# Patch embedding of a ViT tower: from 16 fp32 matmul calls per image on 96 partitions to 36 fp16 ones on 128, with the image loaded as eight column-shifted copies

## The chip, the cores and the metric

The kernel is one program on one core of one Trainium2 chip. The engines are called by the profile's names: PE is the matmul engine (PEld its weight loads), DVE the vector engine, ACT the scalar engine, POOL the GpSimd engine, SP the engine whose queue issues most DMAs. The metric is device time in microseconds (us); lower is better. Of several runs the median counts.

## What is computed

64 images of 3 x 224 x 224 go through a patch embedding, one attention layer and one mixture-of-experts layer. The change touches the first line alone.

```python
# x (64, 3, 224, 224), W (192, 768), b (192,): patches of 16 x 16
# xu = x.reshape(B, C, Hp, p, Wp, p).transpose(0, 1, 2, 4, 3, 5).reshape(B, 196, 768)
# (plain reshape after this transpose: the patch rows mix channels and positions)
h = einsum('bnd,hd->bnh', patches, W) + b          # 64 x 196 x 192, K = 768
h = h + attention(layernorm(h), ...)               # 12 heads, causal, scores against itself
h = h + moe(layernorm(h), ...)                     # 8 experts, top 2, capacity
```

## The kernel before

All tensors are fp32 in DRAM. A matmul that has to be exact enough is done with fp16 high and low parts (high = fp16 of x, low = fp16 of x - high, three products); the patch embedding alone is done in fp32.

The program has three stretches. In the **prologue** the weights are turned by PE, a table `wte` of 38 MB is streamed in 28 pieces over SP's queue and summed by DVE (`wpart`), and the first images are loaded. In the **attention stretch** `over_steps` runs 66 steps, one image further each; two of them (par 0 and 1) are the body of a loop (`Fori`), so that every second step ends with a branch back. In the **expert stretch** (from about 3060 us) the expert weights are applied; the change doesn't touch it.

A step has 12 slots (`s`), one per attention head, and each engine has its own instruction list in slot order; only semaphores tie them together. A slot of PE is: the turning of the softmax of head `s-4` (`turn`, L594), in even slots the sum over V (L607 to L617), the scores of head `s` (L585), in odd slots the projection (`project`, L630, 18 matmuls of 128 x 192 fp16), and a piece of the patch embedding (`tok`, L567). `tok` of an image is cut into 11 pieces, by the lists `TOK_SLOTS` and `TOK_STEPS`: in slots 5 to 11 of one step and 0 to 3 of the next. After the last piece `tok_done` is raised, and DVE adds the bias in slot 4 (`hbuf`, L1054).

DVE takes the row maxima (L971), the low parts of the scaled queries (L981, L984), the low part of the turned softmax (L992), in even slots the low part of the V sums (L1152, L1155), and in slots 4 to 11 the layer norms. ACT makes the high parts (L813, L820, L838), the exponentials (L832) and, in slots 3 to 11, the nine copies `align` (L793) that put an image from the loaded layout `ximg` into the token layout `xtok`. The first of the nine waits for `tok_done` of the image before, since `xtok` has two buffers:

```python
if n == 0:
    sc.wait_ge(x_in, 96 * (at.t + 1))
    wait(sc, tok_done, at.t - 1)
```

POOL scales the exponentials (L1265, one head per slot), does the tiny steps of the layer norms (in slots 6 and 7), copies `xn` (slot 8, `dup_done`, on which PE's turning of `xn` in slot 9 waits, and after it ACT's copy `xT`) and issues the scatter of the routed rows into `BUF` (slot 10).

SP loads the image three steps ahead (`load_x(at.shift(3))`) at the start of each step: 6 DMAs of 189 KB, each in rows of 864 bytes (216 columns): two copies of the image, shifted by 8 columns, on 96 partitions. In the steps -1, 0 and 1 SP also clears `BUF` with 64 DMAs (`empty_slots`), issued behind the `load_x` of the same step, 22, 22 and 20 of them. POOL waits for all of them at the end of step 1:

```python
if isinstance(at.t, int) and at.t == 1 and s == 11:
    wait_first(po, empty_out, 16 * CHUNKS)
```

Of the kernel before, what the change touches and what calls it, by code (L numbers as in the profile page):

```python
# [76 lines left out]
def build(nc, x, tok_W, tok_b, ln_w, W_qk, W_o, wte, gate_w, w13, w2, norm_w, out):  # L77
    ctx = ExitStack()
    with ctx:
# [275 lines left out]
        def _(sp):  # L355
            def load_x(at):

                wait_first(sp, x_al, 9 * at.t)  # L360
# [1021 lines left out]
```

## Time and profile before

| | |
|---|---|
| median of 3 runs | 4126.47 us (4112.99 to 4135.45) |
| profiled execution, first to last instruction | 4116.2 us (the page gives no other time for it) |
| PE, PEld, DVE, ACT, POOL busy | 88%, 76%, 73%, 66%, 56% |
| mean granted TensorE clock | 0.955 |
| DMA | 246.45 MB in 209031 packets |
| chain that ended last, by engine | PE 36%, DVE 29%, issue 17%, POOL 9%, ACT 5% |

The shares are over the whole span; the attention stretch, from about 200 to 3050 us, has its own balance, and the prologue and its first two steps a third one. The time of the profiled execution is 10 us below the median and inside the spread of the runs.

### The profile page before, as it was taken

How to read it: one execution, taken by the hardware profiler on the slowest of the kernel's cores; microseconds unless marked ns; L12 is line 12 of the kernel's file. 1: busy time of each engine (PE TensorE's matmuls, PEld its weight loads, DVE VectorE, ACT ScalarE, POOL GpSimd, SP SyncE). 2: the span in 40 equal slices, each digit the busy share in tenths (PEclk: the TensorE clock that was granted, in tenths of full speed). 3: DMA queues.
4: the chain of work that ended last, by engine and by line, in shares of the span. 5: the costliest groups of instructions: out<-in, count | busy, mean ns of one | idle time of the engine just before them, and what ended most of it. 6: DMA issues, size and time to landing. Idle time of an engine off the chain costs nothing.

```text
span 4116.2 us, 115553 instructions
## 1 busy us (share of the span) xinstructions
PE 3636.9 (88%) x36404; PEld 3136.9 (76%) x36404; DVE 3002.1 (73%) x10160; ACT 2718.8 (66%) x8224; POOL 2299.7 (56%) x4065
## 2 busy tenths in 40 slices
PE   2399999899999999999989999999979999999995
PEld 1288888888888888888888888888956666666663
DVE  6788888788888878888888888888964444444432
ACT  1177777677777777777777777777745555555542
POOL 0045656555555655655655565555646666666664
PEclk9999999899999999999999999999989999999997
DMA  7861111111111111111111111112013333333334
GB/s 245 270 208 34 49 34 35 49 34 34 35 48 34 39 45 34 34 47 36 34 50 34 34 35 48 34 34 49 11 34 57 63 58 63 58 63 58 63 55 120
DMA packets 209031, 246.45 MB, mean 60 GB/s; under 512 B 37897, under 2 KB 188346, under 8 KB 204666
## 3 DMA queue, kind: packets, MB, share of 16 engines
q1 hardware_dynamic: 155258, 195.48, 16.7%
q0 software_dynamic: 53248, 43.84, 7.5%
q8 instruction: 346, 5.67, 0.6%
q14 instruction: 179, 1.47, 0.1%
HBM read 161.21 MB, written 87.61 MB: 60 GB/s over the span
## 4 chain that ended last, share of the span: by engine, by line
PE 36%; DVE 29%; issue 17%; POOL 9%; ACT 5%; SPq 1%; DMA 1%; DVEq 1%; POOLq 1%; ACTq 0%
PE banks L630 7%; POOL SUM L1352 7%; PE banks L585 6%; PE banks L567 4%; DVE mx L971 4%; PE banks L521 4%; DVE PT L992 3%; DVE L L981 3%; PE banks L725 3%; DVE L L984 3%; PE banks L594 3%; DVE OT L1152 2%; PE banks L614 2%; PE banks L607 2%; DVE wpart L935 2%
## 5 line engine op out<-in xcount | busy, mean ns | idle before, releaser
L1265 POOL TENSOR_SCALAR P<-P,rinv,nreg 98x98 f32<-98x98 f32 (+1 forms) x1536 | 871.0, 574 | 944.5 <-DVE rinv L1009 941.4
L1352 POOL DMA_INDIRECT SUM<-stream,desti x320 | 522.3, 1632 | 349.9 <-issue 335.1
L585 PE MATMUL banks<-XT,L 128*98 128x98 f16 (+1 forms) x7680 | 692.5, 234 | 1.4 <-DVE L L984 1.4
L832 ACT ACTIVATE P<-banks,nm 98x98 f32<-98x98 f32 (+1 forms) x1536 | 570.4, 378 | 165.1 <-DVE nm L1012 164.2
L630 PE MATMUL banks<-wo,OT 128*98 128x192 f16 x6912 | 652.1, 250 | 13.5 <-DVE OT L1155 9.5
L813 ACT ACTIVATE L<-xT,q 128x196 f16<-128x196 f32 x1536 | 617.4, 452 | 9.3
L630 PEld LDWEIGHTS banks<-wo,OT 128*98 128x98 f16 x6912 | 590.6, 126 | 24.6 <-DVE OT L1155 24.1
L521 PE MATMUL banks<-zT,w13t 128*128 128x490 f16 x2560 | 574.8, 372 | 19.2 <-DVE w2t L957 11.5
L585 PEld LDWEIGHTS banks<-XT,L 128*98 128x98 f16 x7680 | 576.9, 129 | 2.7 <-DVE L L984 2.3
L567 PE MATMUL banks<-wtok,X 96*98 96x192 f32 x2048 | 565.0, 385 | 0.7 <-DVE hbuf L1054 0.7
L1175 DVE TENSOR_TENSOR raw<-banks,raw 128x490 f32<-128x490 f32 x256 | 171.1, 668 | 480.9 <-ACT raw L873 475.7
L820 ACT ACTIVATE PT<-banks 98x294 f16<-98x294 f32 x768 | 310.6, 404 | 251.1 <-PE banks L594 250.7
L521 PEld LDWEIGHTS banks<-zT,w13t 128*128 128x128 f16 x2560 | 240.5, 97 | 258.9 <-issue 16.3
L567 PEld LDWEIGHTS banks<-wtok,X 96*98 96x98 f32 x2048 | 430.8, 274 | 1.8 <-issue 1.0
L793 ACT ACTIVATE X<-X 32x560 f32<-32x560 f32 (+1 forms) x576 | 367.0, 637 | 92.8 <-PE banks L567 73.2
L992 DVE TENSOR_TENSOR PT<-banks,PT 98x294 f16<-98x294 f32 x768 | 356.7, 464 | 94.7 <-ACT PT L820 72.8
L971 DVE TENSOR_REDUCE mx<-banks 98x1 f32<-98x98 f32 (+1 forms) x1536 | 398.2, 300 | 29.8 <-issue 29.0
L594 PE MATMUL banks<-id,P 98*98 98x98 f32 x2304 | 334.6, 255 | 85.5 <-issue 64.6
L725 PE MATMUL banks<-w2t,X 128*98 128x192 f16 x3840 | 338.1, 247 | 50.7 <-ACT stream L912 49.5
L725 PEld LDWEIGHTS banks<-w2t,X 128*98 128x98 f16 x3840 | 321.9, 124 | 74.2 <-ACT stream L912 60.1
L984 DVE SCALAR_TENSOR_TENSOR L<-xT,q,L 64x196 f16<-64x196 f32 x768 | 363.9, 474 | 11.1
L981 DVE SCALAR_TENSOR_TENSOR L<-xT,q,L 128x196 f16<-128x196 f32 x768 | 324.8, 423 | 57.3 <-ACT L L813 54.3
(195 smaller groups left out, 7097.7 us busy)
## 6 DMA issues: line engine op xcount, KB each, us to landing
X<-x SPq DMA_DIRECT2D x384, 189.0 KB, 3.6
stream<-L_attn_wte SPq DMA_DIRECT2D x28, 1344.0 KB, 6.0
BUF<-empty SPq DMA_DIRECT2D x64, 375.2 KB
rows<-BUF SPq DMA_DIRECT2D x64, 375.2 KB
SUM<-hout SPq DMA_DIRECT2D x64, 147.0 KB
out<-SUM SPq DMA_DIRECT2D x8, 1176.0 KB, 17.7
r<-L_ffn_w SPq DMA_DIRECT2D x64, 96.0 KB
SUM<-stream,desti POOLq DMA_INDIRECT x320, 3.4
```

The costliest lines, as they stand in the source:

```text
L521: mm = pe.matmul(o, w13t[:, pe_, w, col:col + 128], zT[:, pc, z, :], start=(n == 0), stop=(n == 4))
L567: mm = pe.matmul(pACC[0:R, half * E:half * E + E], xtok[:, at.par, R * half:R * half + R, q], wtok[:, q, :], start=(q == 0), stop=(q == 7))
L585: pe.matmul(o, Lh[:, lp, s], XT[:, at.par, part, ab, 0:cols], start=(n == 0), stop=False)
L630: mm = pe.matmul(o, OT[:, p, op, k, R * half:R * half + R], wo[:, wp, 3 * q + k, :], start=(q == 0 and half == 0 and k == 0 and (op, wp) = ...
L725: mm = pe.matmul(o, act[:, pc, ap, k, R * m:R * m + R], w2t[:, pe_, wp, k, :], start=(n == 0 and k == 0 and ap == 0 and wp == 0), stop=(k ...
L813: sc.activation(L[:, h % 3, k, :], xT[:, at.par, ab, :], ACT.Copy, scale=q2[:, ab, h:h + 1]).then_inc(lhi, 1)
L832: sc.activation(P[:, h % 4, cols], banks[0:R, h % 2, cols], ACT.Exp, bias=nm[:, h % 2, half:half + 1], scale=SC, accum_out=sums[:, h % 4, ...
L971: ve.tensor_reduce(mx[:, h % 2, half:half + 1], banks[0:R, h % 2, R * half:R * half + R * (half + 1)], AX.X, ALU.max).then_inc(max_done, 1)
L984: ve.scalar_tensor_tensor(out=Lh[64:128, 2, :], in0=xT[64:128, at.par, 1, :], scalar=q2[64:128, 1, h:h + 1], in1=Lh[64:128, 2, :], op0=ALU ...
L992: ve.tensor_tensor(PT[:, (h // 2) % 2, 1, h % 2, :], pT[0:R, 0:3 * R], PT[:, (h // 2) % 2, 0, h % 2, :], ALU.subtract).then_inc(pt_lo, 1)
L1265: po.tensor_scalar(P[:, h % 4, cols], P[:, h % 4, cols], rinv[:, h % 4, half:half + 1], nreg[:, half:half + 1], ALU.mult, ALU.mult).then_i ...
L1352: po.indirect_dma_start(SUM, bass.IndirectOffsetOnAxis(ap=desti[:, pc, m, :], axis=0), yout[:, pc, m, :], None, bounds_check=N + CHUNK - 1 ...
```

## The change

The image is now loaded as eight copies, shifted by two columns each, on all 128 partitions (partition 8r + k holds row r of a patch row, shifted by 2k columns): 32 DMAs of 16 x 12 x 210 or 16 x 9 x 210 elements per image, in four bands of patch rows, each band with a semaphore of its own. `X` has one buffer, and a band of the next image is loaded when POOL has read that band of this one; the load is issued four steps ahead instead of three. ACT makes the fp16 high part (`high_x`, four instructions per image in slots 4, 6, 8 and 10, instead of nine `align` in slots 3 to 11); POOL makes the low part (`low_x`, four instructions, in slots 5, 7, 9 and 11). The weight `wtok` is split into high and low fp16 parts too, scaled by 256. K = 768 is six chunks of 128 instead of eight of 96; with three products and two halves that is 36 matmuls instead of 16 calls in fp32 (each of which the profile shows as two matmul instructions). Both of ACT's and POOL's instructions read pairs of elements 64 bytes apart and write `xtok` with a stride of 392 bytes between the two of a pair. DVE's bias add divides by 256 on the way.

```diff
-TOK_STEPS = [3, 2, 2, 2, 1, 1, 1, 1, 1, 1, 1]
+TOK_STEPS = [6, 5, 5, 5, 3, 2, 2, 2, 2, 2, 2]
+BANDS = [4, 3, 4, 3]
+BAND_AT = [0, 4, 7, 11]
-XCOLS = SIDE - 8
+XCOLS = SIDE - 14
-        wtok = sb("wtok", [96, 8, E])
+        wtok = sb("wtok", [128, 2, 6, E], F16)
-        X = sb("X", [128, GRID * SIDE + 2 * 8 * TOK])
+        X = sb("X", [128, 3 * GRID * SIDE])
+        xtok = sb("xtok", [128, 2, 2, 6, TOK], F16)
             def load_x(at):
-                wait_first(sp, x_al, 9 * at.t)
-                for half in (0, 1):
-                    ...
-                    for g in range(3):
-                        sp.dma_start(X[32 * g + half:32 * g + 32:2, ...], src[g]).then_inc(x_in, 16)
+                for u, (m, n) in enumerate(zip(BAND_AT, BANDS)):
+                    wait_first(sp, x_lo, 4 * (at.t - 1) + u + 1)
+                    rows_of = x[bass.ds(at.t, 1)].rearrange("o c h w -> (o c h) w")[3 * m * PATCH:3 * (m + n) * PATCH, :]
+                    for k in range(8):
+                        dst = X[k:128:8, 3 * m * SIDE:3 * (m + n) * SIDE].rearrange("p (b w) -> p b w", w=SIDE)[:, :, 0:XCOLS]
+                        src = rows_of[:, 2 * k:2 * k + XCOLS].rearrange("(b r) w -> r b w", r=PATCH)
+                        sp.dma_start(dst, src).then_inc(x_in[u], 16)
...
+            load_x(At(1, 0))
             sp.wait_ge(fill_ready, 1)
...
                 if nxt:
-                    a = at.shift(3)
+                    a = at.shift(4)
                     if not (isinstance(a.t, int) and a.t >= IMAGES):
                         load_x(a)
...
-                    half, q = n // 8, n % 8
-                    mm = pe.matmul(..., xtok[:, at.par, R * half:R * half + R, q], wtok[:, q, :], ...)
+                    half, q, k = n // 18, n // 3 % 6, n % 3
+                    xp, wp = ((0, 0), (1, 0), (0, 1))[k]
+                    mm = pe.matmul(..., xtok[:, at.par, xp, q, R * half:R * half + R], wtok[:, wp, q, :], ...)
...
+            def high_x(at, u):
+                if u == 0:
                     wait(sc, tok_done, at.t - 1)
+                sc.wait_ge(x_in[u], 128 * (at.t + 1))
+                sc.activation(tokens_of(xtok[:, at.par, 0], u), blocks_of(u), ACT.Copy).then_inc(x_hi, 1)
...
-                    if nxt and s >= 3:
-                            align(a, s - 3)
+                    if nxt and s >= 4 and s % 2 == 0:
+                            high_x(a, s // 2 - 2)
...
+            def low_x(at, u):
+                wait_first(po, x_hi, 4 * at.t + u + 1)
+                po.tensor_tensor(tokens_of(xtok[:, at.par, 1], u), blocks_of(u), tokens_of(xtok[:, at.par, 0], u),
+                                 ALU.subtract).then_inc(x_lo, 1)
...
+                    if nxt and s >= 5 and s % 2:
+                            low_x(a, (s - 5) // 2)
                     if nxt and s == 8:
                         wait_first(po, xn_done, 3 * (up.t + 1))
```

Two places show how instructions move. The first is SP's list from the end of the prologue (L416, the last piece of `wte`) through the steps -1, 0 and 1, before the change:

```order
L416 DMA stream<-L_attn_wte 81x192
L365 DMA X<-x 16x14x216 x6
L421 DMA BUF<-empty 98x980 x22
L365 DMA X<-x 16x14x216 x6
L421 DMA BUF<-empty 98x980 x22
L365 DMA X<-x 16x14x216 x6
L421 DMA BUF<-empty 98x980 x20
```

And the same place now, where the four rows of one image stand once and are left out where they come again (twice ahead of the first clearing, once ahead of each of the others):

```order
L427 DMA stream<-L_attn_wte 81x192
L377 DMA X<-x 16x12x210 x8
L377 DMA X<-x 16x9x210 x8
L377 DMA X<-x 16x12x210 x8
L377 DMA X<-x 16x9x210 x8
...
L433 DMA BUF<-empty 98x980 x22
...
L433 DMA BUF<-empty 98x980 x22
...
L433 DMA BUF<-empty 98x980 x20
```

Ahead of the last 20 clearing DMAs there were three image loads of 6 DMAs; there are four of 32 now. The second place is POOL's list in slots 7 and 8 of a step of the loop: the end of a layer norm's tiny steps (`pw`), the scaling of a head (`P`), the copy of `xn`, before the change:

```order
L1279 TENSOR_SCALAR pw<-pw 98x2
L314 REGISTER_ALU
L1265 TENSOR_SCALAR P<-P,rinv,nreg 98x98
L1265 TENSOR_SCALAR P<-P,rinv,nreg 98x196
L314 REGISTER_ALU
L1294 COPY xn<-xn 98x2x64
L1296 TENSOR_TENSOR V<-xn,avg 98x384
```

And now:

```order
L1299 TENSOR_SCALAR pw<-pw 98x2
L327 REGISTER_ALU
L1267 TENSOR_TENSOR xtok<-X,xtok 128x42x6
L327 REGISTER_ALU
L1285 TENSOR_SCALAR P<-P,rinv,nreg 98x98
L1285 TENSOR_SCALAR P<-P,rinv,nreg 98x196
L327 REGISTER_ALU
L1318 COPY xn<-xn 98x2x64
L1320 TENSOR_TENSOR V<-xn,avg 98x384
```

A `low_x` of 42 x 6 = 252 elements per partition now stands ahead of the head's scaling and of the copy of `xn`.

## Rows read from the trace of the kernel before

**Rows 1.** The page, part 1: busy time of each engine over the span

```profile
PE 3636.9 (88%) x36404; PEld 3136.9 (76%) x36404; DVE 3002.1 (73%) x10160; ACT 2718.8 (66%) x8224; POOL 2299.7 (56%) x4065
```

**Rows 2.** Stretches: us, busy PE, PEld, DVE, ACT, POOL (count), clock, DMA share, GB/s

```profile
380.00:2780.00 2400.00, 2232.64 (x24162) 2089.20 (x24161) 2051.22 (x7742) 1839.39 (x5972) 1398.39 (x2796) 0.95 0.15 38
1526.83:1577.48 50.65, 46.31 (x462) 43.28 (x463) 38.17 (x146) 34.24 (x113) 25.92 (x52) 0.87 0.13 34
1577.48:1618.29 40.81, 38.57 (x439) 36.20 (x436) 38.12 (x143) 34.10 (x111) 26.12 (x52) 1.00 0.17 42
1530.00:1535.00 5.00, 3.59 (x28) 3.47 (x28) 0.85 (x3) 1.44 (x5) 0.79 (x3) 0.50 0.87 214
```

**Rows 3.** Timeline of DVE: start, us, instruction [idle before <-releaser]

```profile
1579.46 0.57 DVE L1152 SCALAR_TENSOR_TENSOR OT<-banks,OT 128x392 f16<-128x392 f32 x1 [0.18 <-ACT OT L840]
...
1585.88 0.56 DVE L1152 SCALAR_TENSOR_TENSOR OT<-banks,OT 128x392 f16<-128x392 f32 x1 [0.50 <-ACT OT L840]
...
1590.34 0.44 DVE L981 SCALAR_TENSOR_TENSOR L<-xT,q,L 128x196 f16<-128x196 f32 x1 [0.72 <-ACT L L813]
```

**Rows 4.** Chain that ended last, 1500 to 1620 us: start, us, what

```profile
1587.32 1.49 PE banks L630 x18
1588.80 0.46 PE banks L567 x2
```

**Rows 5.** Timeline of PE at the loop's branch

```profile
1528.40 0.46 PE L594 MATMUL banks<-id,P 98*98 98x98 f32 x3 [2.77 <-issue]
...
1531.41 0.48 PE L609 MATMUL banks<-PT,V 98*128 98x196 f16 x2 [1.84 <-issue]
...
1534.56 0.92 PE L567 MATMUL banks<-wtok,X 96*98 96x192 f32 x2
```

**Rows 6.** Groups by shape, 1500 to 2000 us: busy us, mean ns | idle before

```profile
L793 ACT ACTIVATE X<-X 32x560 f32<-32x560 f32 x67 | 44.8, 668 | 13.3 <-PE banks L567 12.0
L793 ACT ACTIVATE X<-X 32x448 f32<-32x448 f32 x34 | 19.6, 575 | 0.8
L1296 POOL TENSOR_TENSOR V<-xn,avg 98x384 f32<-98x384 f32 x11 | 11.0, 997 | 0.0
L1265 POOL TENSOR_SCALAR P<-P,rinv,nreg 98x98 f32<-98x98 f32 x133 | 77.3, 581 | 170.0 <-DVE rinv L1009 169.6
```

**Rows 7.** Groups by shape, 1500 to 2000 us, and two lines alone (min/median/max ns)

```profile
L1012 DVE TENSOR_SCALAR nm<-mx 98x2 f32<-98x2 f32 x133 | 29.6, 223 | 0.0
L1012 DVE TENSOR_SCALAR nm<-mx x768: 147/169/818, 206.2 to 3026.4; 98x2 f32<-98x2 f32 x192
...
L984 DVE SCALAR_TENSOR_TENSOR L<-xT,q,L x768: 421/494/623, 203.5 to 3021.7; 64x196 f16<-64x196 f32 x192
```

**Rows 8.** Timelines of POOL, PE and ACT in slots 5 to 9

```profile
1556.23 1.22 POOL L1265 TENSOR_SCALAR P<-P,rinv,nreg 98x98 f32<-98x98 f32 x2 [1.73 <-DVE rinv L1009]
...
1566.40 0.29 POOL L1294 COPY xn<-xn 98x128 f32<-98x128 f32 x1
...
1566.93 0.55 PE L657 MATMUL banks<-id,xn 98*128 98x98 f32 x4 [0.15 <-issue]
...
1569.18 0.50 ACT L853 ACTIVATE xT<-banks 128x392 f32<-128x392 f32 x1
```

**Rows 9.** Timeline of SP's DMA queue: start, us over the issues, count

```profile
175.53 3.86 SPq L365 DMA_DIRECT2D X<-x  x6
179.43 29.20 SPq L421 DMA_DIRECT2D BUF<-empty  x22
...
249.09 26.25 SPq L421 DMA_DIRECT2D BUF<-empty  x20
283.05 5.33 SPq L365 DMA_DIRECT2D X<-x  x6
```

**Rows 10.** Chain that ended last, 0 to 260 us: start, us, what

```profile
26.29 5.29 DMA raw<-L_attn_W_o
...
102.67 6.90 DMA r<-L_ffn_w
```

More of the change, by code:

```diff
@@ L170, in build @@
         hout = sb("hout", [R, 2, 2, E])
-        rows = sb("rows", [R, 2, 5, ROW])
-        zT = sb("zT", [128, 2, 3, CHUNK], F16)
+        slots = sb("slots", [128, 10 * ROW + 3 * CHUNK])
+        rows = slots[0:R, 0:10 * ROW].rearrange("p (c r e) -> p c r e", c=2, r=5)
+        zT = slots[:, 10 * ROW:].bitcast(F16).rearrange("p (c a s) -> p c a s", c=2, a=3)
+        raw2 = slots[0:64, 0:2304]
         w13t = sb("w13t", [128, 2, 4, 2 * HID], F16)
@@ L209, in build @@
         empty_out = sem("empty_out")
-        x_in = sem("x_in")
-        x_al = sem("x_al")
+        x_in = [sem(f"x_in{i}") for i in range(4)]
+        x_hi = sem("x_hi")
+        x_lo = sem("x_lo")
+        wtok_lo = sem("wtok_lo")
         tok_done = sem("tok_done")
@@ L504, in _ @@
                     n = 3 * q + k
-                    pe.wait_ge(pt_dve, n) if n >= 2 else pe.wait_ge(pt_act, 10)
+                    pe.wait_ge(pt_dve, n) if n >= 2 else pe.wait_ge(wtok_lo, 6)
                     bank = banks[:, n % 2, 0:E]
@@ L565, in tok @@
                 for n in range(first, first + TOK_STEPS[i]):
-                    half, q = n // 8, n % 8
-                    mm = pe.matmul(pACC[0:R, half * E:half * E + E], xtok[:, at.par, R * half:R * half + R, q],
-                                   wtok[:, q, :], start=(q == 0), stop=(q == 7))
+                    half, q, k = n // 18, n // 3 % 6, n % 3
+                    xp, wp = ((0, 0), (1, 0), (0, 1))[k]
+                    mm = pe.matmul(pACC[0:R, half * E:half * E + E], xtok[:, at.par, xp, q, R * half:R * half + R],
+                                   wtok[:, wp, q, :], start=(q == 0 and k == 0), stop=(q == 5 and k == 2))
                 if i == len(TOK_STEPS) - 1:
@@ L762, in _ @@
             sc.activation(nwT[:], pT[:, 16:32].rearrange("p (a b) -> p a b", a=2), ACT.Copy, scale=W13S).then_inc(pt_act, 1)
-            for q in range(8):
+            for q in range(6):
                 sc.wait_ge(pt_done, 3 + 2 * q)
-                sc.activation(wtok[:, q, :], banks[0:96, q % 2, 0:E], ACT.Copy).then_inc(pt_act, 1)
+                sc.activation(wtok[:, 0, q, :], banks[:, q % 2, 0:E], ACT.Copy, scale=WTS).then_inc(pt_act, 1)
             for n in range(3 * PAIRS):
-                sc.wait_ge(pt_done, 18 + n)
+                sc.wait_ge(pt_done, 14 + n)
                 sc.activation(wo[:, 0, n, :], banks[:, n % 2, 0:E], ACT.Copy, scale=WOS).then_inc(pt_act, 1)
@@ L799, in _ @@
                 unit2(v, v % 2, 0, v // 2)
-            for n in range(9):
-                align(At(0, 1), n)
+            for u in range(4):
+                high_x(At(0, 1), u)
             sc.wait_ge(w_sum, WCHUNKS + 1)
@@ L936, in wte_rows @@
                     wte_next[0] += 1
+            for q in range(6):
+                ve.wait_ge(pt_act, 3 + q)
+                ve.scalar_tensor_tensor(out=wtok[:, 1, q, :], in0=banks[:, q % 2, 0:E], scalar=WTS, in1=wtok[:, 0, q, :],
+                                        op0=ALU.mult, op1=ALU.subtract).then_inc(wtok_lo, 1)
             wte_rows()
@@ L1291, in step @@
                         po.tensor_tensor(pw1[:, 5, :], pw1[:, 4, :], pw1[:, 1, :], ALU.mult).then_inc(r1_done, 1)
+                    if nxt and s >= 5 and s % 2:
+                        a = at.shift(3)
+                        if not (isinstance(a.t, int) and a.t >= IMAGES):
+                            low_x(a, (s - 5) // 2)
                     if nxt and s == 8:
```

56 lines of the change are left out of this document (25 added, 31 removed).

## The prediction

> **What bounds the kernel now.** I read the busy shares of the page first. PE leads with 88% [rows 1], but that is an average over three stretches, so I went on to stretches of the attention part. From 380 to 2780 us, where nothing but the loop runs, PE is busy 93% of the time, DVE 85%, ACT 77%, POOL 58% [rows 2]. The two steps of one turn of the loop differ: the one behind the branch takes 50.65 us, the other 40.81 us, and DVE works 38.1 to 38.2 us in both [rows 2]. So the undisturbed step is DVE plus 2.7 us; PE's 38.57 us in it is a modelled, pipelined busy time and no proof that PE is the bound.
>
> The timeline of DVE says where its gaps are. In the undisturbed step the large ones are 0.18 and 0.50 us for `OT` (PE's sums over V in slots 0 and 2 come late) and 0.72 us for `L` [rows 3]. The chain of waits explains the last one: PE's projection, PE's last piece of `tok`, then ACT's first `align`, which waits for `tok_done`, then ACT's `L`, which DVE needs [rows 3, 4, 6]. So PE sets the pace from slot 10 to slot 3, and DVE from slot 4 to slot 10. In the step behind the branch PE stands still twice, 2.77 and 1.84 us, with "issue" as the only cause [rows 5], and its clock is then granted at 0.50 (1.2 of 2.4 GHz) [rows 2]. None of that is work of the patch embedding.
>
> **The change, part by part.**
>
> PE: a call of `tok` takes 0.46 us on the chain (two records), and 18 fp16 matmuls of the same 192 columns take 1.49 us, 0.083 us each [rows 4]. Per image 16 x 0.46 = 7.4 us become 36 x 0.083 = 3.0 us. The time of PE counts only where PE sets the pace. From slot 10 to slot 3 there are six calls, and twelve matmuls afterwards: 2.76 us become 1.0 us.
>
> ACT: the line through 668 ns for 560 elements and 575 ns for 448 [rows 6] gives 0.83 ns per element and 0.20 us fixed. So `high_x` costs 0.48 us (336 elements) or 0.41 us (252), 1.8 us per image, if the stride costs nothing, against 5.7 us for nine `align`. Twice that still saves 2.1 us, and ACT has spare time. What counts is that the wait for `tok_done` moves from slot 3 to slot 4, where ACT has just waited for PE's turning of the same slot; the 0.72 us go.
>
> Undisturbed step: 0.18 + 0.50 + 0.72 = 1.4 us saved at most, since DVE has nothing else to win. Step behind the branch: two calls of the six lie ahead of the branch (0.6 us), four in the slow stretch, where the first takes 0.92 us [rows 5], at a saving of about 1.3 us together; with ACT's wait, which overlaps them in part, 2.4 us. I leave the two stops and the slow clock as they are.
>
> POOL: `low_x` isn't in this trace. The nearest row is the subtraction of 384 elements in 997 ns [rows 6], 2.6 ns per element: 0.87 and 0.65 us, 3.0 us per step. That is the lower bound, as its operands are contiguous. The upper bound is POOL's worst row per element, 98 elements in 581 ns [rows 6], 5.9 ns: 2.0 and 1.5 us, 7.0 us per step. I take 4 us, nearer to the same operation. POOL has 14.7 us idle in the undisturbed step [rows 2], so its sum doesn't bind. Two of its effects reach DVE. DVE's tiny `nm` takes 169 ns in the median, but 223 ns in the mean and up to 818 ns, and line 984 takes 494 ns in the median, but 421 at its shortest [rows 7]. There are 12 of each per step: 12 x 54 + 12 x 73 ns, about 1.5 us per step while POOL works 26 [rows 2, 7]. Four more us add 0.2 us in proportion; as an upper bound I take half the step's present sum again, 0.8 us, since the new instructions are long ones; I take 0.5. The other effect is a rival below.
>
> Steady sum: undisturbed -1.4 + 0.5 = -0.9 us, behind the branch -2.4 + 0.5 = -1.9 us, -2.8 us per turn. Of 66 steps 63 come after step 1: 31 turns, **-87 us**.
>
> SP and DMA in the loop: 32 issues per step, at 0.64 us each where SP is alone and 0.89 us in the loop [rows 9], are 21 to 28 us of a 40 us step. The DMA engines moved 214 GB/s at a share of 0.87 [rows 2], so 246 GB/s at most; an image is 128 x 42 x 840 bytes = 4.5 MB, 18.4 us. Both fit. A band is issued when `low_x` has read it (slots 5 to 11) and needed in slot 4 to 10 of the next step, some 35 us later: this cover costs nothing while a step lasts longer than about 30 us.
>
> Start: here the loads are not covered. An image costs SP 20.6 us (32 x 0.643) instead of 3.9 us [rows 9]. Image 0 stands ahead of `wte` and of `W_o`, whose landing is on the chain, and image 1 ahead of the expert weights `r`, whose landing is on the chain as well [rows 10]: +16.7 us each. Images 2, 3 and 4 stand ahead of the clearing DMAs, which already run at the DMA's pace (29.20 us for 22 [rows 9]): +16.7 us each. Image 5 is new there, since the load moved one step forward and stands ahead of the last 20: +20.6 us. Sum 104 us. POOL waits at the end of step 1 for all 64 to land. Before, the last was issued at 275.3 us, and step 1 ended at about 283 us, as the next load shows, which waits for ACT's copies of that step [rows 9]; with some 4 us for the landing that leaves 4 us of slack. Four `high_x` in place of nine `align` ahead of the loop win another 4 us. Net **+96 us**, once; everything stops within two slots of POOL. Bounds: 85 us (loads at the DMA's 18.4 us) to 115 us (0.7 us per issue).
>
> Sum: 4116.2 + 96 - 87 = 4125 us for the profiled execution, +9 us. The median stands 10.3 us above that execution, so I predict 4137 us with one more us for the clock's warm-up behind the stop. What a measurement of this kernel can tell from no change is about 0.5%, 21 us.
>
> **Rivals.**
>
> *Forecast* (chance 0.45): steady gain between 1.8 and 3.5 us per turn, -56 to -109 us; with the start 4110 to 4170 us.
>
> *Slower: POOL becomes late in slot 8* (0.28). The new `low_x` of slot 7 delays the copy of `xn`, which begins at 1566.40 us [rows 8], and with it PE's turning of `xn`, ACT's `xT` and DVE's scaled queries. The turning ends at 1567.48 us and `xT` begins at 1569.18 us [rows 8], 1.7 us later, of which 0.6 us is ACT's copy in slot 9 [rows 6] that the change removes: 1.1 us of slack. From a `low_x` of 252 elements longer than 1.1 us on, each further us costs one per step. For it: POOL's last pause ahead of the copy is 1.73 us, in slot 5 [rows 8]. Against: the lower bound of 0.65 us fits. At the upper bounds, 2.0 us in slot 5 less that pause and 1.5 us in slot 7, POOL is 1.8 us late, 0.7 us more than the slack; with 0.8 us of DVE held, -1.4 - 2.4 + 2 x 1.5 = -0.8 us per turn are left, -25 us: 4126.5 + 96 - 25 = 4197 us.
>
> A stronger form of it: the Trainium skill, "SBUF — State Buffer", section "Who interferes with whom", says that DVE and GpSimd share one port pair as an exclusive lock, so that a DVE instruction with two SBUF inputs is blocked for the whole of a GpSimd instruction that reads SBUF. The trace bears it out in part only: line 984, with two SBUF inputs, is lengthened by 73 ns in the median and 202 ns at most [rows 7], not by the 581 ns of the `P` beside it [rows 6]. If DVE were held half of a 1 us `low_x` at each of the four, 2 us per step, the loop would lose 0.6 us per undisturbed step instead of gaining: about 4230 us, chance 0.05, inside the 0.28.
>
> *Faster: the stops behind the branch shrink* (0.17). Today the image load begins just there (DMA share 0.87 [rows 2]); now it comes in bands, the last of them later. For it: the second stop lies in that load. Against: the first stop begins ahead of it. Without the second stop and half of the slow clock, 4 us more per turn: 4137 - 124 = 4013 us; with half of that 4075 us.
>
> *Start cheaper than summed* (0.10): if the images' loads or the clearing overlap better, +40 instead of +96: 4081 us.
>
> **How the numbers follow.** The forecast case runs from -16 to +43 us against the median; a third of it lies above +21 us. Slower by over 0.5%: 0.28 + 0.15 = 0.43. Faster: 0.17 and 0.08 of the last two, together 0.25. The rest, 0.32, is within 0.5%. The range reaches to 4210 us, a little beyond POOL's upper bounds, leaving out the lock and the worst of POOL (0.08), and down to 4055 us, leaving out the far half of the faster rival (0.10). The likeliest case alone has 4110 to 4170 us.
>
> **What would show it.** Right: a row of the matmuls on `xtok` with 0.083 us each on the chain; POOL's `low_x` between 0.6 and 1.5 us; POOL waiting some 60 us for the clearing DMAs at about 300 to 375 us; undisturbed steps near 39.9 us and steps behind the branch near 48.8 us on this pair's scale; no wait of ACT for `tok` any more. Wrong: no wait of POOL for the clearing (then the start is mis-sized), waits of PE for `xn` in slot 9 of more than 0.5 us or DVE busy above 39.5 us per step (then POOL's rival), or a clock that stays at full level behind the branch (then the faster rival).

## The result

The change makes the kernel slower: 4437.14 us in the median against 4119.73 us, a ratio of 1.077 (95% interval 1.074 to 1.080). The profiled execution spans 4426.6 us, 310.4 us more than the one before. I had forecast 4137 us.

To see where the time went I follow the loop by DVE's `nm` of the first head of each image (line 1012 before, 1022 now), once per step. From its start times in the trace:

```
kernel    step 3   step 8   step 60   one turn = (step 60 - step 8) / 26   last nm
before     327.9    552.1    2875.9    89.38                               3026.4
after      427.2    666.5    3175.7    96.50                               3332.1
```

The start costs 99.3 us up to step 3 (forecast: 96). From there to the last `nm`, 30 turns, another 206.4 us are lost, where I had forecast a gain; the last 4.7 us lie behind the loop. One turn takes 7.1 us more, not 2.8 us less.

The page's busy times and the stretches of the changed kernel (the columns are those of [rows 2]; the two last stretches are one step behind the branch and one undisturbed step):

```profile
PE 3497.9 (79%) x36656; PEld 2970.9 (67%) x36656; DVE 3315.2 (75%) x10166; ACT 2637.1 (60%) x7902; POOL 2625.6 (59%) x4321
```

```profile
500.00:2780.00 2280.00, 1858.43 (x21347) 1713.42 (x21345) 2040.41 (x6785) 1550.66 (x5000) 1470.05 (x2645) 0.94 0.42 105
...
1527.20:1574.60 47.40, 39.88 (x436) 36.73 (x437) 39.41 (x137) 30.67 (x98) 27.33 (x53) 0.89 0.34 85
1574.60:1624.00 49.40, 39.86 (x473) 36.87 (x470) 46.33 (x152) 35.04 (x116) 33.08 (x59) 0.97 0.47 116
```

DVE has the same instructions as before (the bias add in another form), and yet it is busy for 39.4 + 46.3 = 85.7 us in a turn instead of 76.3 [rows 2]. The loss sits in the undisturbed step: over 25 turns it takes 49.2 us in the mean instead of 41.9, the step behind the branch 47.2 instead of 47.6. So DVE's instructions have become longer. Which ones, the groups by shape say (1500 to 2000 us, as in [rows 6]):

```profile
L994 DVE SCALAR_TENSOR_TENSOR L<-xT,q,L 64x196 f16<-64x196 f32 x124 | 93.5, 754 | 1.8
L991 DVE SCALAR_TENSOR_TENSOR L<-xT,q,L 128x196 f16<-128x196 f32 x124 | 60.7, 490 | 3.9 <-ACT L L819 2.7 <-issue 0.4
L1002 DVE TENSOR_TENSOR PT<-banks,PT 98x294 f16<-98x294 f32 x124 | 57.6, 465 | 10.4 <-ACT PT L826 6.8
...
L1044 DVE TENSOR_SCALAR xf<-h,mv,pw 98x192 f32<-98x192 f32 x22 | 22.9, 1081 | 0.0
...
L799 ACT ACTIVATE xtok<-X 128x336 f16<-128x336 f32 x21 | 36.0, 1714 | 0.0
L799 ACT ACTIVATE xtok<-X 128x252 f16<-128x252 f32 x21 | 28.3, 1347 | 0.0
...
L1267 POOL TENSOR_TENSOR xtok<-X,xtok 128x336 f16<-128x336 f32 x21 | 35.7, 1699 | 0.0
L1267 POOL TENSOR_TENSOR xtok<-X,xtok 128x252 f16<-128x252 f32 x21 | 28.0, 1331 | 0.0
```

L994, L991 and L1044 (L984, L981 and L1034 before, where they took 473, 422 and 382 ns in the mean of the same stretch) are longer; L1002, which reads PSUM, is not. ACT's and POOL's new instructions take 1.3 to 1.7 us, 4.4 ns for each further element on both engines, (1714 - 1347) / 84 and (1699 - 1331) / 84. The timelines of DVE and POOL show what the long ones have in common:

```profile
1609.64 2.08 DVE L1044 TENSOR_SCALAR xf<-h,mv,pw 98x192 f32<-98x192 f32 x2
...
1613.49 2.19 DVE L994 SCALAR_TENSOR_TENSOR L<-xT,q,L 64x196 f16<-64x196 f32 x1
```

```profile
1609.68 1.35 POOL L1267 TENSOR_TENSOR xtok<-X,xtok 128x252 f16<-128x252 f32 x1
...
1613.14 1.12 POOL L1285 TENSOR_SCALAR P<-P,rinv,nreg 98x98 f32<-98x98 f32 x2 [0.31 <-DVE rinv L1019]
1614.23 1.71 POOL L1267 TENSOR_TENSOR xtok<-X,xtok 128x336 f16<-128x336 f32 x1
```

The 2.19 us instruction, of 421 ns at its shortest [rows 7], ends at 1615.68 us, within 0.3 us of the end of `low_x` (1615.94 us). No idle time stands ahead of it, so it doesn't wait for a semaphore; it is held while it is in work. This is no single case: from step 8 to step 60, 104 of the 624 L994 take over 1 us, and each of them ends 0.10 to 0.27 us ahead of the end of a `low_x`. They also begin 0.33 us or more ahead of that `low_x`, this one by 0.74 us, when POOL still scales `P`; with its own 0.42 us it would have been done before. What keeps it in work up to then the profile doesn't show. And POOL is late in slot 8, as one rival had it: PE's turning of `xn` had waited 0.15 us [rows 8] and waits 1.05 us now.

```profile
1612.09 0.55 PE L670 MATMUL banks<-id,xn 98*128 98x98 f32 x4 [1.05 <-POOL xn L1318]
```

The start, on SP's queue and on POOL's timeline:

```profile
302.07 28.45 SPq L433 DMA_DIRECT2D BUF<-empty  x22
330.57 21.84 SPq L377 DMA_DIRECT2D X<-x  x32
352.45 25.38 SPq L433 DMA_DIRECT2D BUF<-empty  x20
```

```profile
382.46 0.91 POOL L1285 TENSOR_SCALAR P<-P,rinv,nreg 98x98 f32<-98x98 f32 x2 [65.41 <-DMA BUF<-empty]
```

The last 20 clearing DMAs begin 103.4 us later than before (352.45 against 249.09 us [rows 9]), and POOL stands still for 65 us.

### The profile page after: what moved, and what is told of

Its sections match the earlier page's. It is cut to its first block, busy times and chain, and to the rows that moved or that the text cites. A ratio compares the mean times of both kernels' runs of the same rounds, so it can differ in the third digit from the quotient of the medians.

```text
span 4426.6 us, 121489 instructions
## 1 busy us (share of the span) xinstructions
PE 3497.9 (79%) x36656; PEld 2970.9 (67%) x36656; DVE 3315.2 (75%) x10166; ACT 2637.1 (60%) x7902; POOL 2625.6 (59%) x4321
## 4 chain that ended last, share of the span: by engine, by line
DVE 32%; issue 21%; PE 21%; POOL 11%; ACT 7%; SPq 5%; POOLq 1%; DMA 1%; DVEq 0%; ACTq 0%
POOL SUM L1376 7%; DVE L L994 5%; DVE PT L1002 4%; DVE mx L981 4%; PE banks L643 3%; PE banks L738 3%; PE banks L533 3%; SPq L377 3%; DVE xf L1044 3%; DVE OT L1163 2%; PE banks L627 2%; DVE L L991 2%; PE banks L607 2%; PE banks L620 2%; PE banks L598 2%
## 5 line engine op out<-in xcount | busy, mean ns | idle before, releaser
L643 PE MATMUL banks<-wo,OT 128*98 128x192 f16 x6912 | 702.2, 261 | 59.8 <-DVE OT L1166 59.8
L643 PEld LDWEIGHTS banks<-wo,OT 128*98 128x98 f16 x6912 | 632.6, 133 | 79.6 <-DVE OT L1166 70.4
L819 ACT ACTIVATE L<-xT,q 128x196 f16<-128x196 f32 x1536 | 660.3, 488 | 0.0
L533 PE MATMUL banks<-slots,w13t 128*128 128x490 f16 x2560 | 575.2, 372 | 21.7 <-DVE w2t L967 11.5
L994 DVE SCALAR_TENSOR_TENSOR L<-xT,q,L 64x196 f16<-64x196 f32 x768 | 560.1, 729 | 11.4
L607 PEld LDWEIGHTS banks<-id,P 98*98 98x98 f32 x2304 | 211.7, 129 | 510.0 <-issue 348.0
L1267 POOL TENSOR_TENSOR xtok<-X,xtok 128x336 f16<-128x336 f32 (+1 forms) x256 | 386.9, 1519 | 203.8 <-ACT xtok L799 203.8
L981 DVE TENSOR_REDUCE mx<-banks 98x1 f32<-98x98 f32 (+1 forms) x1536 | 399.0, 301 | 59.5 <-issue 58.8
L1002 DVE TENSOR_TENSOR PT<-banks,PT 98x294 f16<-98x294 f32 x768 | 357.0, 465 | 113.0 <-ACT PT L826 90.3
L533 PEld LDWEIGHTS banks<-slots,w13t 128*128 128x128 f16 x2560 | 240.4, 97 | 261.0 <-issue 18.7
L991 DVE SCALAR_TENSOR_TENSOR L<-xT,q,L 128x196 f16<-128x196 f32 x768 | 380.4, 495 | 27.1 <-ACT L L819 22.0
L799 ACT ACTIVATE xtok<-X 128x336 f16<-128x336 f32 (+1 forms) x256 | 390.3, 1539 | 6.5 <-PE banks L580 4.6
```

The costliest lines, as they stand in the source:

```text
L533: mm = pe.matmul(o, w13t[:, pe_, w, col:col + 128], zT[:, pc, z, :], start=(n == 0), stop=(n == 4))
L607: mm = pe.transpose(pT[0:R, R * k:R * k + R], P[:, h % 4, R * k:R * k + R], id32[0:R, 0:R])
L643: mm = pe.matmul(o, OT[:, p, op, k, R * half:R * half + R], wo[:, wp, 3 * q + k, :], start=(q == 0 and half == 0 and k == 0 and (op, wp) = ...
L819: sc.activation(L[:, h % 3, k, :], xT[:, at.par, ab, :], ACT.Copy, scale=q2[:, ab, h:h + 1]).then_inc(lhi, 1)
L981: ve.tensor_reduce(mx[:, h % 2, half:half + 1], banks[0:R, h % 2, R * half:R * half + R * (half + 1)], AX.X, ALU.max).then_inc(max_done, 1)
L994: ve.scalar_tensor_tensor(out=Lh[64:128, 2, :], in0=xT[64:128, at.par, 1, :], scalar=q2[64:128, 1, h:h + 1], in1=Lh[64:128, 2, :], op0=ALU ...
```

## The experiments

Three theories of the lost turn. **Hold**: `low_x`, with two SBUF operands, keeps DVE's instructions with SBUF operands from ending until it ends itself. **Lateness**: 6 us more of POOL per step delay its other work, on which PE and DVE wait. **Traffic**: 4.5 MB of image DMA per step slow the engines down. All turns below are worked out as above, from steps 8 and 60, each in one profiled execution.

**One element instead of 336.** POOL's four instructions stay, with next to no work.

```diff
-po.tensor_tensor(tokens_of(xtok[:, at.par, 1], u), blocks_of(u), tokens_of(xtok[:, at.par, 0], u), ALU.subtract).then_inc(x_lo, 1)
+one = (slice(None), slice(0, 1), slice(0, 1), slice(0, 1))
+po.tensor_tensor(tokens_of(xtok[:, at.par, 1], u)[one], blocks_of(u)[one], tokens_of(xtok[:, at.par, 0], u)[one], ALU.subtract).then_inc(x_lo, 1)
...
```

> Leaves out nearly all of the low part: each of POOL's four low_x works on one element per partition instead of 336 or 252 (the plane is filled with zeros at the start); waits, DMAs, ACT's copies and PE's 36 matmuls stay. Hold theory (DVE is held by the long low_x, 6.5 us per turn) and lateness theory (POOL's 6 us per step delay its other work): the turn falls from 96.5 us to 85.6 to 88 us, L994 back to 0.47 us in the mean, span about 4116 + 99 - 31 x 1.5 to 3.8 = 4100 to 4170 us. Traffic theory (4.5 MB of image DMA per step slow DVE and code fetches): the turn stays above 94 us and the span above 4360 us.

The turn is 85.50 us, the span 4105.2 us, the ratio to before 0.995 (0.993 to 0.998). Traffic falls as the main cause: all DMAs are still there. The length of `low_x` costs 96.50 - 85.50 = 11.0 us per turn; and 89.38 - 85.50 = 3.9 us is what the change wins without it, with the rest of the change in place, ACT's long copies included.

**One SBUF operand instead of two.** First with the same elements:

```diff
-po.tensor_tensor(tokens_of(xtok[:, at.par, 1], u), blocks_of(u), tokens_of(xtok[:, at.par, 0], u), ALU.subtract).then_inc(x_lo, 1)
+po.tensor_scalar(tokens_of(xtok[:, at.par, 1], u), blocks_of(u), 2.0 ** -12, None, ALU.mult).then_inc(x_lo, 1)
```

> The low part is wrong here: POOL's four instructions scale the image by 2**-12 with one SBUF input instead of subtracting two, with the same output and the same access to X, and I expect the same length, 1.3 and 1.7 us. Hold theory, with the second SBUF input as its cause: L994 back to 0.47 us, L1044 to 0.38 us, the turn at 87 to 90 us. Hold theory with any long POOL instruction as its cause, and lateness theory: turn unchanged at 95 to 97 us; the two differ in L994, 0.75 us in the mean under the first, 0.48 us under the second.

The instruction became longer, which I had not expected: the groups by shape of this run are

```profile
L994 DVE SCALAR_TENSOR_TENSOR L<-xT,q,L 64x196 f16<-64x196 f32 x133 | 61.7, 464 | 2.0
...
L1267 POOL TENSOR_SCALAR xtok<-X 128x336 f16<-128x336 f32 x22 | 50.1, 2276 | 1.9
L1267 POOL TENSOR_SCALAR xtok<-X 128x252 f16<-128x252 f32 x23 | 41.7, 1812 | 1.9
```

Although POOL works 2 us more per step than in the change, L994 is back at 464 ns, and the turn is 91.52 us, between the ranges of the two theories. To compare at equal length, the same on fewer tokens:

```diff
+m = GRID * BANDS[u] - (14 if u % 2 else 17)
+part = (slice(None), slice(0, m))
-po.tensor_scalar(tokens_of(xtok[:, at.par, 1], u), blocks_of(u), 2.0 ** -12, None, ALU.mult).then_inc(x_lo, 1)
+po.tensor_scalar(tokens_of(xtok[:, at.par, 1], u)[part], blocks_of(u)[part], 2.0 ** -12, None, ALU.mult).then_inc(x_lo, 1)
...
```

> The low part is wrong here: as in the run with one SBUF input (an image scaled by 2**-12, turn 91.5 us), but on 39 and 28 tokens instead of 56 and 42, so that each of POOL's four instructions lasts as long as low_x does, 1.70 and 1.33 us. What is left between this run and the change is then only whether the instruction holds DVE. Hold theory: L994 stays at 0.46 us, the turn takes 88 to 90 us: of the 11.0 us per turn that low_x costs, 6 to 8 are the hold and 3 to 4 POOL's lateness. Lateness theory (the hold only shifts waits about): turn 94 us or more.

```profile
L994 DVE SCALAR_TENSOR_TENSOR L<-xT,q,L 64x196 f16<-64x196 f32 x133 | 63.8, 480 | 2.1
...
L1269 POOL TENSOR_SCALAR xtok<-X 128x234 f16<-128x234 f32 x23 | 38.2, 1661 | 1.9
L1269 POOL TENSOR_SCALAR xtok<-X 128x168 f16<-128x168 f32 x22 | 28.9, 1314 | 1.8
```

The turn is 88.26 us. So the 11.0 us split into 88.26 - 85.50 = 2.8 us that a POOL instruction of this length costs with one operand, and 96.50 - 88.26 = 8.2 us that the subtraction costs beyond it. DVE's busy time bears the second out as hold: from step 8 to step 60 it is 2247.4, 2017.0 and 1992.4 us in the change, in this run and in the run with one element, 86.4, 77.6 and 76.6 us per turn; 8.9 us of it go with the subtraction. The 2.8 us are lateness for the greater part, but 1.0 us of DVE's lengthening is left in them, for the one-operand instruction holds DVE too, only less often:

```profile
1546.97 1.66 POOL L1269 TENSOR_SCALAR xtok<-X 128x234 f16<-128x234 f32 x1
```

```profile
1547.44 1.21 DVE L1022 TENSOR_SCALAR nm<-mx 98x2 f32<-98x2 f32 x1
1547.57 1.08 DVE L991 SCALAR_TENSOR_TENSOR L<-xT,q,L 128x196 f16<-128x196 f32 x1
```

Once in each of the 26 turns an `nm` (0.17 us of work) and the L991 behind it stay in work until some 25 ns after POOL's instruction. No L994 is held so: the longest takes 724 ns. Nor do 2.8 and 8.2 us part the two causes cleanly in the change itself, since an engine that is held hides some of the other's lateness: PE's waits for `xn` come to 3.8 us per turn here and to 2.1 us in the change. The runs differ from `low_x` in the second operand and in the kind of instruction together; which of these makes the hold dearer, they do not tell.

**The subtraction alone, in the kernel before.** Nothing of the change but four subtractions per step, on idle buffers (`planes` are two halves of `zT`, fp16 places 392 bytes apart):

```diff
+def sub(at, u):
+    n = 56 if u % 2 == 0 else 42
+    wait_first(po, extra, 4 * at.t + u)
+    d, h = (pl[:, :, 0:n].rearrange("p (j q) n -> p n j q", j=3) for pl in planes)
+    b = raw[0:R, 0:39 * n].rearrange("p (n j w) -> p n j w", j=3, w=13)[:, :, :, 0:2]
+    po.tensor_tensor(d, b, h, ALU.subtract).then_inc(extra, 1)
...
+if main and s >= 5 and s % 2:
+    sub(at, (s - 5) // 2)
```

> The kernel before, with nothing of the change but four extra subtractions per step on POOL in slots 5, 7, 9 and 11, on idle buffers, whose output nobody uses: 336 or 252 fp32 elements minus as many fp16 ones, written to fp16 places 392 bytes apart, without any wait on other engines. Hold theory: they alone bring the loss, L984 and its neighbours are held until each subtraction ends, and the turn of 89.4 us grows by 8 to 12 us (the 11.0 us between the change with one element and the change), span 4360 to 4490 us. If the hold needs the image's DMA traffic or ACT's long copies beside it: turn 89.4 to 93 us.

The turn grows from 89.38 to 96.85 us and the span to 4352.2 us, by 236 us: a little less than I expected. The 7.5 us per turn are the greater part of the 11.0 us that `low_x` costs the change; hold and lateness are both in them (PE waits for `xn` here too, 2.1 us per turn). POOL and DVE on the timeline:

```profile
1528.29 1.71 POOL L1264 TENSOR_TENSOR zT<-raw,zT 98x336 f16<-98x336 f32 x1
...
1528.35 2.33 DVE L1042 TENSOR_SCALAR z<-xf,pw 98x192 f32<-98x192 f32 x2
```

Two DVE instructions, of 338 ns each in the median, take 2.33 us; the first of them lasts 2.07 us and ends 0.43 us after the subtraction, 0.11 us after POOL's next instruction, a conversion of `V`. Neither the image's DMA traffic nor `high_x` is needed for that.

**Where the length comes from.** The four bands with four access patterns:

```diff
-po.tensor_tensor(tokens_of(xtok[:, at.par, 1], u), blocks_of(u), tokens_of(xtok[:, at.par, 0], u), ALU.subtract).then_inc(x_lo, 1)
+d, b, h = tokens_of(xtok[:, at.par, 1], u), blocks_of(u), tokens_of(xtok[:, at.par, 0], u)
...
+if u == 0:
+    b = flat32[:, 0:n].rearrange("p (n j q) -> p n j q", **shape)
+    h = flat16[:, 0, 0:n].rearrange("p (n j q) -> p n j q", **shape)
+elif u == 1:
+    d, b, h = flat16[:, 1, 0:n], flat32[:, 0:n], flat16[:, 0, 0:n]
+elif u == 2:
+    d = flat16[:, 2, 0:n].rearrange("p (n j q) -> p n j q", **shape)
+po.tensor_tensor(d, b, h, ALU.subtract).then_inc(x_lo, 1)
...
```

> The low part is wrong here: the four low_x of an image have different access patterns: the first (336 elements) reads two contiguous buffers and writes as now; the second (252) is contiguous throughout; the third (336) reads as now and writes a contiguous buffer; the fourth (252) is unchanged. My prediction's price, 2.6 ns per element: all near 0.65 to 0.9 us except the unchanged one at 1.33 us, if the pattern is what makes the difference. If the write is the dear part, the first stays at 1.7 us and the third falls to 0.9 us; if the reads are, the other way round. Hold theory: DVE's lengthened instructions are held as long as the POOL instruction beside them lasts, so the held time falls with the lengths, by about 1.5 to 2.5 us per step, and the turn to 91 to 94 us.

```profile
L1279 POOL TENSOR_TENSOR xtok<-slots 128x336 f16<-128x336 f32 x10 | 16.9, 1689 | 0.0
L1279 POOL TENSOR_TENSOR xtok<-X,xtok 128x252 f16<-128x252 f32 x10 | 13.1, 1311 | 0.0
L1279 POOL TENSOR_TENSOR slots<-X,xtok 128x336 f16<-128x336 f32 x10 | 12.1, 1211 | 0.0
L1279 POOL TENSOR_TENSOR slots<-slots 128x252 f16<-128x252 f32 x10 | 6.6, 662 | 0.0
```

Contiguous throughout, 252 elements take 0.66 us, the 2.6 ns per element of [rows 6]. Strided reads alone make 336 elements 1.21 us, strided writes alone make them 1.69 us, as long as both together: the writes of two bytes, 392 bytes apart, set the length. But the turn became longer, 98.81 us, where I had expected 91 to 94 us. The hold now falls for the greatest part on `nm`, on which ACT's exponentials wait:

```profile
1532.64 1.00 POOL L1335 TENSOR_TENSOR V<-xn,avg 98x384 f32<-98x384 f32 x1
1533.62 0.91 POOL L1300 TENSOR_SCALAR P<-P,rinv,nreg 98x98 f32<-98x98 f32 x2
1534.50 1.21 POOL L1279 TENSOR_TENSOR slots<-X,xtok 128x336 f16<-128x336 f32 x1
```

```profile
1533.01 2.73 DVE L1024 TENSOR_SCALAR nm<-mx 98x2 f32<-98x2 f32 x1
```

`nm`, a work of 0.17 us, begins beside one subtraction of POOL and ends with the next, and isn't let go in the 0.9 us between the two. So the price depends on which instruction meets POOL's, not on POOL's length alone. Why the hold reaches over the scalings of `P`, beside which L994 is not held elsewhere, stays open.

**The subtraction on DVE**, at the end of slots 5, 7, 9 and 11:

```diff
-po.tensor_tensor(tokens_of(xtok[:, at.par, 1], u), blocks_of(u), tokens_of(xtok[:, at.par, 0], u), ALU.subtract).then_inc(x_lo, 1)
+ve.tensor_tensor(tokens_of(xtok[:, at.par, 1], u), blocks_of(u), tokens_of(xtok[:, at.par, 0], u), ALU.subtract).then_inc(x_lo, 1)
...
```

> Complete result. The four low_x stand on DVE, at the end of slots 5, 7, 9 and 11, instead of on POOL. Hold theory: no DVE instruction is lengthened any more; if DVE does 336 elements in some 0.4 us (its L991 takes 0.42 us for 196), 1.4 us per step are added to DVE's 38.1 and the turn takes 88 to 90 us, span 4170 to 4240 us. If the access pattern makes them as slow as on POOL and ACT (1.3 to 1.7 us each), 6 us per step are added: turn 96 to 98 us, no better than now. Lateness theory: between the two, by what DVE pays, since POOL is relieved in both.

No gain: turn 95.52 us, ratio 1.077 (1.072 to 1.083). L994's successor is back at 483 ns, but DVE pays for the pattern itself, 1.67 and 1.29 us:

```profile
L959 DVE TENSOR_TENSOR xtok<-X,xtok 128x336 f16<-128x336 f32 x22 | 36.7, 1668 | 0.1
L959 DVE TENSOR_TENSOR xtok<-X,xtok 128x252 f16<-128x252 f32 x21 | 27.0, 1287 | 0.0
```

**Another layout**, once with `low_x` on POOL and once on DVE:

```diff
-xtok = sb("xtok", [128, 2, 2, 6, TOK], F16)
+xtok = sb("xtok", [128, 2, 2, TOK, 6], F16)
...
-mm = pe.matmul(..., xtok[:, at.par, xp, q, R * half:R * half + R], ...)
+mm = pe.matmul(..., xtok[:, at.par, xp, R * half:R * half + R, q], ...)
```

> Complete result. xtok is laid out with the token ahead of the six chunks, so that ACT and POOL write and POOL reads xtok contiguously, and PE reads its stationary operand with a stride of 12 bytes instead. From the four forms (336 elements: 1.21 us with contiguous writes, 252 elements: 0.66 us with all contiguous) I expect low_x at 1.0 to 1.2 and 0.8 to 0.95 us, high_x alike. Hold theory: the held time falls with it, by about a third, unless the phase turns against it as in the four forms; turn 91 to 95 us, DVE busy 1 to 1.5 us less per step. If PE's loads with a stride are slower, the rows of the matmuls on xtok show it: more than 0.083 us each.

> Complete result. The same layout with the four low_x on DVE. No hold by a long POOL instruction is left, so the turn is 85.5 us (the run with one element) plus what DVE's four instructions take in two steps, less what idle time takes up. If the write pattern was what made them 1.29 and 1.67 us, they fall to 0.4 to 1.2 us: turn 88 to 92 us, span 4180 to 4300 us. If DVE is as slow as before, 95.5 us again.

Groups by shape of the run on POOL, then DVE's row and PE's weight loads (min/median/max ns) of the run on DVE:

```profile
L799 ACT ACTIVATE xtok<-X 128x336 f16<-128x336 f32 x22 | 11.2, 507 | 0.0
...
L1267 POOL TENSOR_TENSOR xtok<-X,xtok 128x336 f16<-128x336 f32 x22 | 20.4, 929 | 0.0
```

```profile
L959 DVE TENSOR_TENSOR xtok<-X,xtok 128x336 f16<-128x336 f32 x24 | 12.0, 501 | 0.1
```

```profile
L580 PEld LDWEIGHTS banks<-wtok,xtok x2304: 208/232/239, 220.2 to 3016.9; 128*98 128x98 f16 x192
```

ACT and POOL are shorter than I expected, at 0.51 and 0.93 us, DVE lies in its range of 0.4 to 1.2 us; PE pays with weight loads of 232 ns. On POOL the turn is 89.03 us (I had expected 91 to 95), on DVE 87.86 us (88 to 92), 1.5 us less than before; the time of the version on DVE, with the start unchanged, is 4177.38 us, 1.014 of before (1.012 to 1.017).

**The start.** POOL's wait for the clearing, moved to its first scatter:

```diff
-if isinstance(at.t, int) and at.t == 1 and s == 11:
-    wait_first(po, empty_out, 16 * CHUNKS)
 if prev2 and s == 10:
     ...
+    po.wait_ge(empty_out, 16 * CHUNKS)
     for half in (0, 1):
```

> Complete result. POOL waits for the 64 clearing DMAs only ahead of its first scatter, in slot 10 of step 2, instead of at the end of step 1. If the start's 99 us are what I summed (a stall of all engines on that wait, at the DMA's pace), some 37 us of the 59 us stall are hidden behind the first ten slots of step 2 and the span falls to 4385 to 4400 us, the turn unchanged at 96.5 us. If image 5 (needed by ACT from slot 4 of step 2 on) is as late as the clearing, the stall only moves to ACT and less than 10 us are won.

Step 4 begins at 436.3 us instead of 474.8 us, 38.5 us earlier; the ratio falls from 1.077 to 1.066 (1.063 to 1.069). The turn is 97.07 us with the same loop, 0.6 us longer, so differences of that size between turns mean nothing here. The other way, a quarter of the load:

```diff
-for k in range(8):
+first = isinstance(at.t, int) and at.t == 0
+for k in range(8 if first else 2):
...
-sc.wait_ge(x_in[u], 128 * (at.t + 1))
+sc.wait_ge(x_in[u], 32 * at.t + 128)
```

> The change with only two of the eight shifted copies loaded for every image but the first (the other partitions keep image 0, so the result is another one): 8 DMAs of a band's size instead of 32. My sum of the start: 15.5 us of SP's issuing less for each of five images, 77 us, so step 3 begins at some 345 to 360 us instead of 427 us. Turn: unchanged at 96 to 97 us if the image's DMA traffic costs the engines nothing; some us less if it lengthens DVE or the code fetches behind the branch.

Step 3 begins at 382.8 us, 44 us earlier and not 67 to 82 us. SP's queue and POOL's timeline of this run show the floor under it:

```profile
290.73 13.10 SPq L378 DMA_DIRECT2D X<-x  x8
303.87 25.14 SPq L434 DMA_DIRECT2D BUF<-empty  x20
```

```profile
301.26 1.35 POOL L1268 TENSOR_TENSOR xtok<-X,xtok 128x252 f16<-128x252 f32 x1
333.77 0.92 POOL L1286 TENSOR_SCALAR P<-P,rinv,nreg 98x98 f32<-98x98 f32 x2 [31.17 <-DMA BUF<-empty]
```

With one buffer `X`, image 5's last band is issued only when POOL's `low_x` of slot 11 has read image 4's (302.6 us), and the 20 clearing DMAs stand behind it on SP. So even a cheap load leaves POOL waiting 31 us. The turn, 95.25 us, is 1.2 us below the change's, with a DMA share of 0.13 from 500 to 2780 us instead of 0.42: traffic costs at most that.

**Two versions without the subtraction**, both with the clearing wait moved. In the first everything is kept, in fp32:

```diff
-wtok = sb("wtok", [128, 2, 6, E], F16)
+wtok = sb("wtok", [128, 6, E])
-xtok = sb("xtok", [128, 2, 2, 6, TOK], F16)
+xtok = sb("xtok", [128, 2, 6, TOK])
-TOK_SLOTS = [5, 6, 7, 8, 9, 10, 11, 0, 1, 2, 3]
-TOK_STEPS = [6, 5, 5, 5, 3, 2, 2, 2, 2, 2, 2]
+TOK_SLOTS = [5, 6, 7, 8, 9, 10, 11]
+TOK_STEPS = [3, 2, 2, 2, 1, 1, 1]
...
```

> Complete result, nothing on POOL or DVE: the eight copies on 128 partitions stay, ACT copies the four bands in fp32, and PE multiplies in fp32, 12 calls (K of 128) in slots 5 to 11 instead of 16 in slots 5 to 3; POOL waits for the clearing ahead of its first scatter. No hold and no lateness: the turn is near the 85.5 us of the run with one element, 85 to 88 us, PE's longer calls falling into DVE's slots. Start: 99 us less 38 us. Span 4116 + 61 - 31 x 1.4 to 4.4 = 4040 to 4135 us, at its middle a little faster than before.

In the second the low part of the image is left out:

```diff
-half, q, k = n // 18, n // 3 % 6, n % 3
-xp, wp = ((0, 0), (1, 0), (0, 1))[k]
+half, q, wp = n // 12, n // 2 % 6, n % 2
-TOK_SLOTS = [5, 6, 7, 8, 9, 10, 11, 0, 1, 2, 3]
-TOK_STEPS = [6, 5, 5, 5, 3, 2, 2, 2, 2, 2, 2]
+TOK_SLOTS = [5, 6, 7, 8, 9, 10, 11]
+TOK_STEPS = [4, 4, 4, 3, 3, 3, 3]
...
```

> Leaves the low part of the image out (the image is rounded to fp16, the weights keep both parts): 24 matmuls in slots 5 to 11 instead of 36 in slots 5 to 3, no low_x, POOL's wait for the clearing ahead of its first scatter. Turn 85 us or a little less, as with one element; start 61 us. Span 4116 + 61 - 31 x 4 to 5 = 4020 to 4055 us, 1.5 to 2.3% faster than before.

The fp32 version beats both kernels: 4072.87 us, 0.988 of before (0.987 to 0.990), turn 85.82 us. The fp16 one has 4077.39 us, 0.991 (0.989 to 0.993), and a turn of 85.72 us: 24 matmuls instead of 36, all in slots 5 to 11, win nothing over the 85.50 us with one element, so its span of 4070.0 us missed my 4020 to 4055.

## Why the prediction was wrong

**PE's part came out in size, in part by luck.** I had 1.4 + 2.4 = 3.8 us per turn from PE's shorter calls and ACT's lost wait, and left PE's two stops behind the branch as they were; without the subtraction the turn falls by 3.9 us. The waits from step 8 to step 60 (26 turns; in all, times, longest) tell more, before and in the run with one element:

```profile
DVE OT L1152 <- ACT OT L840: 154.1, 104, 4.7
PE banks L594 <- issue: 57.7, 25, 2.8
PE banks L609 <- issue: 52.6, 25, 2.6
DVE L L981 <- ACT L L813: 38.9, 52, 0.8
```

```profile
DVE OT L1163 <- ACT OT L846: 68.3, 76, 2.3
DVE L L991 <- ACT L L819: 14.4, 52, 0.3
```

DVE's wait for `L` falls by 0.5 us per step, not by all of its 0.72 us. Its wait for `OT` falls by 3.3 us per turn, 2.9 us of them in the step behind the branch, where PE's second stop (L609, 2.0 us per turn) is gone in every turn; the mean granted clock rises from 0.95 to 0.97. That is what my faster rival had as its condition. The second stop stays in the kernel before with the four subtractions, which loads its image as before, and is gone in the fp32 version as well, whose turn is as short. So the stop goes with the rest of the change, and how much of the 3.9 us is due to it and how much to PE's shorter calls no run separates. The first stop did not shrink: 57.7 us before, 80.0 us in the run with one element, there put to "issue" in 13 turns and to a late `P` in 12.

ACT's `high_x` took 1.71 and 1.35 us, not 0.48 and 0.41, as its condition (that the stride costs nothing) did not hold; but ACT had room, and it cost nothing that the turn of 85.50 us shows.

**The start was right**: 96 us forecast, 99.3 us measured, and SP's sum of 104 us came out as 103.4 us. With a quarter of the load the same kind of sum failed, since it lacks the floor that the one buffer `X` sets.

**The step that failed is the price of POOL's effect on DVE**, where I took 0.5 us per step out of 0.2 to 0.8 us. It measured 8.2 / 2 = 4.1 us per step between equally long instructions with two operands and with one. My own sign of it came up, DVE busy above 39.5 us in a step (46.3 us), but it stood there for POOL's rival as a whole. I had worked the price out from what DVE loses beside the scalings of `P` (12 x 54 + 12 x 73 ns), instructions with one SBUF operand, and scaled it by POOL's busy time. The runs show that this scale doesn't carry over: one operand for 1.66 us leaves L994 at 480 ns in the mean, two operands for 1.70 us hold it until their end whenever it is in work as they begin. I gave the lock a chance of 0.05, at half of a 1 us instruction, with the argument that L984 is not held by `P`. The trace of before had a nearer neighbour: POOL's only long subtraction, line 1296, and DVE's `nm` beside it, on their timelines of the kernel before:

```profile
1516.10 1.00 POOL L1296 TENSOR_TENSOR V<-xn,avg 98x384 f32<-98x384 f32 x1
```

```profile
1516.31 0.81 DVE L1012 TENSOR_SCALAR nm<-mx 98x2 f32<-98x2 f32 x1
```

`nm` ends at 1517.12 us, as the subtraction does (1517.10 us). The 818 ns of [rows 7] are such a case too; I read them as a tail and priced the median and the mean.

The Trainium skill, "SBUF — State Buffer", section "Who interferes with whom", which I had weighed and set aside, lists on DVE's side what the runs show: instructions with two SBUF inputs contend, and `tensor_scalar` can in some forms; L994, L991, L1044 and `nm` are held, L1002 with a PSUM input is not (465 ns, 464 before). On POOL's side it names every GpSimd instruction that reads SBUF. The runs agree in part: the one-operand instruction of 1.66 us holds `nm` and L991 once a turn to its end, but no L994 beside it or beside `P` for that length, and the hold by two operands is much the dearer.

**POOL's lateness**, which the sum put at nothing, was a rival and is real: at most 2.8 us per turn. Its condition, a `low_x` of 252 elements longer than 1.1 us, was met with 1.33 us; by the rival's own rule that is 0.2 us per step, so its price was too low as well. `low_x` sums to 2 x 1.70 + 2 x 1.33 = 6.1 us per step; I took 4, between bounds of 3.0 and 7.0, leaning on the row with contiguous operands. The Trainium skill, "SBUF — State Buffer", section "Door 1: The DMA port swizzle (why `[64,N]` ≈ `[32,N]`)", says that each access which crosses to a new line of 16 bytes pays; the four forms agree: of 252 elements the strided take 1.31 us and the contiguous 0.66 us.

The sum, with what was measured in place of what I took: -3.9 + 2.8 + 8.2 = +7.1 us per turn where I had -2.8 (as differences of the turns of four kernels the three must add up so); over 30 turns and with the start, 99 + 213 = 312 us against the 310.4 us found (the last steps, which load no image, lose less). My range ended at 4210 us because the hold stood outside it with its chance of 0.05. Of the rivals on the faster side the cheaper start did not come about; of the shorter stops the second did, and its gain is inside the 3.9 us.

## What to carry to other kernels

Before work is moved to an engine that is idle, look for the instruction of the same kind that already runs there, and read what ends together with it on the neighbour: the maximum of 818 ns beside a median of 169 was a mechanism, not a tail. Price a copy by the pattern that it writes, two bytes at 392 bytes' distance or a contiguous run, before the engine that does it. And a queue that a one-off wait stands behind (here the clearing DMAs behind image loads) has to be summed apart from the loop; moving the wait to the first use was worth 38 us.
